# Interleaving the first and second products of neighbouring steps in a mixture-of-experts stage

**Trace summary.** How to read it: one execution, slowest core, us unless ns; L and a number is a source line. 1 busy time by engine, 2 the same in 40 slices (tenths; PEclk the granted TensorE clock), 3 DMA queues, 4 the chain that set the end, 5 groups by cost and what they waited for, 6 DMA issues and landing times.

```text
span 1384.5 us, 19460 instructions
## 1 busy us (share of the span) xinstructions
PE 1229.9 (89%) x7230; PEld 860.3 (62%) x7230; DVE 730.0 (53%) x1848; ACT 513.9 (37%) x1135; POOL 264.0 (19%) x256
## 2 busy tenths in 40 slices
PE   6888789999999999999989988976389999999993
PEld 4655445555556564646735544444279999999993
DVE  3776654646565555656424555554245464645540
ACT  1113224343343434343324444422246354544530
POOL 3200010101011111101110022213203232323232
PEclk9889579999999999999989999986599999999997
DMA  4054000003000300000070011101333434344422
GB/s 100 16 172 121 1 1 1 1 1 111 1 1 1 111 1 1 1 1 1 1 296 12 12 35 35 50 35 58 86 94 68 111 70 110 70 111 77 91 23 25
DMA packets 57597, 73.26 MB, mean 53 GB/s; under 512 B 11296, under 2 KB 51488, under 8 KB 56992
## 3 DMA queue, kind: packets, MB, share of 16 engines
q1 hardware_dynamic: 43984, 56.37, 13.5%
q0 software_dynamic: 11904, 15.31, 6.5%
q10 hardware_dynamic: 1616, 0.34, 0.1%
HBM read 46.48 MB, written 25.52 MB: 52 GB/s over the span
## 4 chain that ended last, share of the span: by engine, by line
PE 38%; DVE 4%; issue 3%; DMA 2%; POOL 2%; ACT 1%; POOLq 0%; SPq 0%; DVEq 0%; ACTq 0%
PE banks L2018 13%; PE banks L2003 11%; PE banks L1471 6%; PE banks L1520 2%; POOL dispatched L1420 2%; PE banks L1478 1%; PE banks L1479 1%; PE banks L1469 1%; PE banks L1989 1%; DMA out<-shared,token_of 1%; PE banks L1549 1%; DMA w_raw<-in_L_ffn_c_fc 0%; PE banks L1508 0%; DMA dispatched<-x_norm,scatter_at 0%; PE banks L1533 0%
## 5 line engine op out<-in xcount | busy, mean ns | idle before, releaser
L1978 POOL DMA_INDIRECT out<-shared,token_of x64 | 105.8, 1653 | 289.8 <-DMA out<-shared,token_of 198.9
L1106 DVE TENSOR_REDUCE neg_max<-banks 128x8 f32<-128x1024 f32 x64 | 78.2, 1222 | 133.8 <-PE banks L729 129.6
L2018 PE MATMUL banks<-w_proj_hi,gelu_hi 128*120 128x256 f32 x512 | 144.2, 282 | 1.4 <-DVE shared L2067 1.4
L2018 PE MATMUL banks<-w_proj_hi,gelu_lo 128*120 128x256 f32 x512 | 143.2, 280 | 0.0
L2018 PE MATMUL banks<-w_proj_lo,gelu_hi 128*120 128x256 f32 x512 | 142.8, 279 | 0.0
L2053 ACT ACTIVATE hidden<-banks 128x480 f32<-128x480 f32 x128 | 71.5, 559 | 167.2 <-issue 159.2
L2101 DVE TENSOR_TENSOR gelu_lo<-hidden,gelu_hi 128x480 fp32r<-128x480 f32 x128 | 84.3, 659 | 88.4 <-ACT gelu_hi L2055 88.4
L1001 ACT ACTIVATE probsT<-banks 128x512 f32<-128x512 f32 x128 | 69.5, 595 | 154.0 <-PE banks L755 154.0
L827 PE MATMUL banks<-h1T,w 128*128 128x512 f32 x224 | 103.9, 606 | 3.9 <-ACT h1T L1005 3.4
L838 PE MATMUL banks<-w,ff1T 128*128 128x256 f32 x448 | 106.2, 385 | 0.0
L2003 PE MATMUL banks<-x_expertT_hi,w_fc_hi 128*128 128x480 f32 x256 | 98.5, 385 | 5.4 <-issue 5.4
(11 more groups left out here) (261 smaller groups left out, 2284.6 us busy)
## 6 DMA issues: line engine op xcount, KB each, us to landing
w<-in_L_txt_W SPq DMA_DIRECT2D x8, 1024.0 KB, 8.5
w_raw<-in_L_ffn_c_fc SPq DMA_DIRECT2D x8, 1024.0 KB, 6.7
w_raw<-in_L_ffn_c_proj SPq DMA_DIRECT2D x8, 1024.0 KB, 7.8
dispatched<-zero_rows SPq DMA_DIRECT2D x4, 1950.0 KB, 17.8
shared<-dispatched SPq DMA_DIRECT2D x16, 487.5 KB, 4.6
out<-hidden SPq DMA_DIRECT2D x24, 128.0 KB, 1.8
tok_x<-in_x SPq DMA_DIRECT2D x8, 256.0 KB, 3.5
w_qkv<-in_L_txt_Wq SPq DMA_DIRECT2D x4, 256.0 KB, 3.6
```

Of the source, the lines that this page charges most:

```text
L1106: ch.link(nc.vector.tensor_reduce(out=NM[:], in_=ps[:, BA:BA + 2, :].rearrange("p b (i l) -> p (b i) l", i=4), op=ALU.max, axis=AX.X, nega ...
L1978: pool.indirect_dma_start(out=s["acc"], out_offset=bass.IndirectOffsetOnAxis(ap=TI[:, n % RING, t:t + 1], axis=0), in_=YO[:, n % 2, t, :], ...
L2018: last = nc.tensor.matmul(ps[0:CT, 5 + t % 2, 0:D], GH[x][:, h, m, t * CT:(t + 1) * CT], PJ[e % 2][y][:, m, :], start=((m, x, y) == (0, 0, ...
```

**Old kernel.**

| what | value |
|---|---|
| median of three runs (lowest, highest) | 1388.15 us (1383.97, 1389.78) |
| profiled execution: its own time / its span | 1386.27 / 1384.5 us |
| TensorE busy over the span | 1229.9 us (89%) |
| TensorE busy and granted clock, 1082 to 1104 us | 22.00 of 22.00 us, 1.00 |
| longest waits of TensorE from 985 us on | 19.0 us for the rows of the first step, 3.5 us issue |
| L1978, the scatter-adds of GpSimd | 64, mean 1653 ns; idle before them 289.8 us, 198.9 of it for the transfer before |
| the last rows scaled, L2067: starts | 1353.73, 1356.40, 1359.23, 1362.07 us |
| the last scatter-add starts | 1377.79 us |

**Task.**

```python
# four stages in one launch: attention-free mixer, 4-layer text encoder, linear attention, then experts
def _moe_forward(x, w_g, c_fc, c_proj):      # N = 3072 tokens, D = 256, H = 1024, 8 experts, capacity 960
    ...
    exp_batches = jnp.einsum('nec,nd->ecd', sec_mask, xf)
    h = jax.nn.gelu(jnp.einsum('ecd,edh->ech', exp_batches, c_fc), approximate=False)
    exp_out = jnp.einsum('ech,ehd->ecd', h, c_proj)
    out = jnp.einsum('nec,ecd->nd', cb, exp_out)
    return out.reshape(B, T, D)
...
h = h + _L0_ffn_ref(_layernorm(h, axis=-1), L0_ffn_w_g, L0_ffn_c_fc, L0_ffn_c_proj)
```

**Modification.** TensorE and VectorE now run the two kinds of tiles mixed: two tiles of `up(n+1)`, one tile of `down(n)`, four times over. `columns(n+2)`, with its `columns_out` and `meta` on VectorE, stands between the last two tiles of `up(n+1)` and the last tile of `down(n)`. The last step's four `down` tiles stay in one run. ScalarE, GpSimd and the DMA queues keep their programs; the matmuls, the tiles and the buffers are the same.

```diff
-            def up(n):
+            def up(n, some):
...
-                for m in range(MC):
+                for m in some:
...
-            def down(n):
+            def down(n, some):
...
-                for t in range(TH):
+                for t in some:
...
             columns(0)
-            up(0)
+            up(0, range(MC))
             columns(1)
-            for n in range(STEPS):
-                if n + 1 < STEPS:
-                    up(n + 1)
-                if n + 2 < STEPS:
-                    columns(n + 2)
-                down(n)
+            for n in range(STEPS - 1):
+                for t in range(TH):
+                    up(n + 1, (2 * t, 2 * t + 1))
+                    if t == TH - 1 and n + 2 < STEPS:
+                        columns(n + 2)
+                    down(n, (t,))
+            down(STEPS - 1, range(TH))
...
-            for n in range(STEPS):
-                if n + 1 < STEPS:
-                    split_gelu(n + 1)
-                if n + 2 < STEPS:
-                    columns_out(n + 2)
-                    meta(n + 2)
-                rows_out(n)
+            for n in range(STEPS - 1):
+                for t in range(TH):
+                    split_gelu(n + 1, (2 * t, 2 * t + 1))
+                    if t == TH - 1 and n + 2 < STEPS:
+                        columns_out(n + 2)
+                        meta(n + 2)
+                    rows_out(n, (t,))
+            rows_out(STEPS - 1, range(TH))
```

More of the change, by code:

```diff
@@ L2060, in _, with rows_out @@
         def _(dve):
-            def rows_out(n):
+            def rows_out(n, some):
                 h = n % 2
@@ L2095, in weight_lo, with split_gelu @@
                 nc.vector.tensor_tensor(out=lo, in0=raw, in1=hi.bitcast(F32), op=ALU.subtract).then_inc(g[("fc_lo", "pj_lo")[which]], 1)
-            def split_gelu(n):
+            def split_gelu(n, some):
                 dve.wait_ge(g["down_mm"], START + n * TH - TH)
-                for m in range(MC):
+                for m in some:
                     dve.wait_ge(g["g_hi"], START + n * MC + m + 1)
@@ L2106, in _ @@
             meta(0)
-            split_gelu(0)
+            split_gelu(0, range(MC))
             columns_out(1)
             meta(1)
-            for n in range(STEPS):
-                if n + 1 < STEPS:
-                    split_gelu(n + 1)
-                if n + 2 < STEPS:
-                    columns_out(n + 2)
-                    meta(n + 2)
-                rows_out(n)
+            for n in range(STEPS - 1):
[6 more added lines that the diff above has]
+            rows_out(STEPS - 1, range(TH))
 def _constants():
```

**Outcome.** The kernel now needs 1.1% more time.

| | before | after |
|---|---|---|
| median of four runs (lowest, highest) | 1386.68 us (1383.97, 1389.78) | 1401.77 us (1401.20, 1403.22) |
| ratio to before, 95% interval | | 1.011 (1.0085 to 1.0135) |
| profiled execution: its own time / its span | 1386.27 / 1384.5 us | 1402.14 / 1400.3 us |
| last second product scaled, start | 1362.07 us | 1384.48 us |
| from there to the end of the span | 22.4 us | 15.8 us |

The kernel is 1.1% slower. The two profiled spans differ by 15.8 us. The last second product comes 22.4 us later, and the stretch behind it is 6.6 us shorter. The expert stage starts only 0.4 us later (first products at 994.2 instead of 993.8 us), so nearly all of the change lies inside it.

A forecast was written before the change was run, and what follows sets the result against it. The prediction took TensorE to bound the expert stage; plus 19 us of waits and minus 7 us at the tail made plus 12 to 13 us on 1388, forecast 1401 us, range 1391 to 1409.

The forecast's parts named there:

- TensorE bounds the stage and no matmul goes away: Expert stage: TensorE is busy for all of a step at clock 1.00; the change can only add or remove waits.
- the columns come 5.0 to 5.1 us after the first products end: Expert steps: split input columns ready about 5.0 to 5.1 us after first products; transposes and one second tile cover 3.7.
- TensorE waits 1.4 us, 14 times: Before the first products of each of steps 2 to 15, TensorE waits 1.4 us for columns: plus 19 us.
- the tail gains 6 to 8 us: Kernel's end: step 15's first scatter-add can start about 6 us before the last product, saving 6 to 8 us.
- The sum, plus 12 to 13 us: Whole kernel: plus 19 for waits, minus 7 for the tail, gives plus 12 to 13 us on 1388.
- The way to a time that isn't slower: Columns only 0.3 us late: steps lose 4 us, tail gains 7, kernel ends at 1385 us; no separate chance given.

**Why the prediction came true, and where its sizes were off.**

The main cause of the 15.1 us is that TensorE waits 14 times for the next step's input columns; each such step takes 24.18 us instead of the 22.62 of the mixed order without the wait, 22 us in all, of which a shorter end of the kernel gives 6.6 back. Mixing the tiles left the transposes where they were with respect to the first products, but moved three of the four second tiles, which had hidden VectorE's copies, in front of them. With the transposes moved one quarter earlier and all else kept mixed, the waits disappeared and the kernel took 1380.46 us, where the change took 1401.77 us and the kernel before 1385.0 us beside it. With two second tiles behind the transposes instead of one it took 1381.30 us.

- That TensorE bounds the stage and no matmul goes away: borne out. TensorE is busy 1231.5 us, before 1229.9, and its granted clock held at 1.00 through the waits in the middle of the stage.
- That the columns come 5.0 to 5.1 us after the first products end, while only 3.7 us of work cover them: it was 4.96 us (1104.29 to 1109.25 us) and 3.65 us (0.74 for the transposes, 2.91 for the tile behind them). The prediction allowed for ScalarE being less behind, and it was: its last gelu starts 0.2 us after the transposes instead of 0.5. The delay before the change was 5.24 us and not 5.4: eight tiles of first products take 10.46 us, not 10.3, and so end at 1114.29 us.
- That TensorE waits 1.4 us, 14 times, and that this makes plus 19 us: the mechanism, the count and the size of one wait hold, for from start to start it is 1.41 us. But a wait costs more than itself. In a step with the wait the first two tiles of first products behind it take 2.69 instead of 2.61 us, and the tile of second products ahead of the step's transposes 2.92 instead of 2.84; why, the runs don't show. Against the mixed order without the wait, a step takes 24.18 instead of 22.62 us, 1.56 more; 14 of these are 22 us. This term, 3 us too small, is the step that missed.
- That switching between the two kinds of tiles costs nothing was assumed silently. It costs 0.10 us a step, about 1.4 us in all. One wait of 1.4 us on the second products of the first step went away, which pays for it.
- That the tail gains 6 to 8 us: 6.6 us, from 22.4 to 15.8 us behind the last product. The reason given was only step 14's burst. With steps 14 and 15 alone mixed, the gain was 3.2 us, because step 13's burst still held the chain of scatter-adds; the rest needs the earlier steps spread too. The first scatter-add of the last step started 4.9 us before the last product was scaled, where about 6 had been forecast.
- The sum, plus 12 to 13 us, was 15.1 us by the medians and 15.8 us by the profiled spans: plus 22.4 up to the last product, minus 6.6 behind it. That 1401 us was forecast and 1401.77 measured is partly luck: the change was put 2 to 3 us too low, and the time before, 1388 us, was 1.3 us above the median of four runs.
- The way to a time that isn't slower, columns only 0.3 us late, needed VectorE's queue to be over 1 us shorter. With one weight piece of 0.6 us put behind the copies in seven steps, exactly those seven waits fell from 1.23 to 0.65 us and the kernel took 1396.35 us. So the wait is set by VectorE's queue, and the piece that was moved, of the weights of the second products, was not needed by what TensorE waited for. In the other seven steps the last piece belongs to the weights of the very first products that wait, so it could not be moved in this way.

The Trainium skill, page "TensorE: Matmul & The Clock Gate", section "Architectural detail: the array is 16× 32×32, not 1× 128×128", states that ScalarE and VectorE work through their queues strictly first in, first out. The trace agrees: the copies, whose transposes had been issued 2.6 us earlier (1104.29 us), started only after the gelu split and the weight piece (1106.90 us).

What the prediction didn't mention: weights are now needed sooner after the transfer that brings them starts. ScalarE waits 51.4 us for them in all, before 1.7. In one step of the kernel before, ScalarE splits the first piece 9.9 us after its transfer is issued (1097.90 to 1107.75 us); in one after, it does so 7.0 us after it (1110.12 to 1117.12 us), and has waited 3.66 us. It costs TensorE nothing: with two second tiles behind the transposes, 36.2 us of these waits remained and TensorE waited for none of them.

**What to carry to other kernels.**

When blocks of two kinds are interleaved, list what each block was hiding: a transpose with its copies needs as much work behind it as the copies' engine has queued, gelu tail and unrelated pieces included, and it may have to move a slot earlier to keep it. Spreading the producers of a serial chain of transfers shortens the end of the kernel, in full only if the steps ahead of the last are spread as well: here 3.2 us with the last two steps alone, 6.6 with all. Price a wait of TensorE from start to start of its matmuls, and against a whole step without the wait: here 1.24 us of shown idle was 1.41 us from start to start and made the step 1.56 us longer.

**What the runs showed of the hardware beyond expectation.**

- A wait that the profile shows as 1.24 us of TensorE's idle is 1.41 us from start to start, since the last matmul ahead of it is shown busy for 0.28 us where the next would start after 0.12. The same holds for the shorter waits: shown as 0.65 us, they made the tile ahead 3.71 instead of 2.91 us. The step is longer by 0.16 us more, in two other places, with the granted clock at 1.00.
- Alternating two tiles of 128x480 products with one of 128x256 products, without any wait, cost TensorE 0.10 us in a step of 22.5 us (22.62 against 22.52).
- TensorE's idle is labelled "issue" here although it ends a wait on VectorE: in two kernels the matmul started 0.10 us after VectorE's last copy ended, and the wait followed when VectorE's queue was shortened.
- An indirect scatter-add of 120 rows of 256 floats that waits for the one before it repeats every 4.4 to 4.7 us, 1.6 of it on GpSimd. The Trainium skill, page "DMA: Bandwidth & Descriptors", section "🎯 Rules for kernel authors", asks for that wait, since an accumulating transfer can lose another's addition to the same bytes. No run here took the wait away.
